# Attention with two banks for the scores of the maxima and three for the key tiles' scores, in place of three and two

## The chip, the core and the metric

The kernel runs on one core of a Trainium2 chip. The metric is the device time of the whole program in microseconds (us). Times before are a median of three runs; the profile is of one more execution.

## What is computed

A graph attention layer over 1250 nodes and 20000 edges is followed by a causal self-attention over the same 1250 rows and a dense mixture of eight experts. The change lies in the self-attention alone, which is, for each of 8 heads of 64 columns:

```
q = _l2norm(q) * scale * qn_g
k = _l2norm(k) * scale * kn_g
scores = jnp.einsum('bhqd,bhkd->bhqk', q, k) * dh ** (-0.5)
causal = jnp.tril(jnp.ones((n, n), bool))
scores = jnp.where(causal, scores, jnp.finfo(scores.dtype).min)
attn = jax.nn.softmax(scores, axis=-1)
o = jnp.einsum('bhqk,bhkd->bhqd', attn, v)
```

## The kernel before, in words

The 1250 rows are padded to 10 tiles of 128. The program is a sequence of blocks: the node projection, the maxima and sums over edges, the projection of the heads (`project_heads`), the attention (`attend`), its output projection (`combine_heads`) and the experts (`run_experts`). Every block names for each engine, in Python, the instructions in order, and semaphores written out by hand tie the engines together. Nothing else schedules them. `attend` holds 24 slots, eight heads by three chunks of queries: chunk 0 is tiles 0 to 3, chunk 1 is tiles 4 to 7, chunk 2 is tiles 8 and 9.

For each head the scores are made twice, by different routes.

- **The scores of the maxima** (`score`, lines 1601 and 1604). For a query tile i the 128 rows of scores against keys 0 to (i+1)*128 are made in pieces of at most 512 columns, one PSUM region of one bank each, with the causal mask added by a small matmul on the diagonal (L1604). VectorE takes the negated maximum of each piece out of PSUM (`maxima`, L1516). There are 18 pieces in a head. I number them 0 to 17 in program order: 0 to 3 belong to chunk 0 (128, 256, 384 and 512 columns), 4 to 11 to chunk 1 (512, 128, 512, 256, 512, 384, 512, 512), and 12 to 17 to chunk 2 (512, 512, 128, 512, 512, 256). Piece n of the whole sequence goes to region n modulo `REGIONS`, and TensorE waits with it until the maximum of piece n - `REGIONS` has been read (`maxed`).
- **The key tiles' scores** (`keys`, L1620 and L1621). For a chunk of queries and a key tile the scores come out transposed, keys on the partitions, with the maximum subtracted by the second matmul. ScalarE takes the exponential out of PSUM (L1481), POOL cuts the diagonal block (L1415), and the weights then multiply the values (`values`, L1636). There are 4, 8 and 10 key tiles in the three chunks. Tile n of the whole sequence goes to bank n modulo 2, and TensorE waits with it until the exponential of tile n - 2 is done (`weighed`).

TensorE's order in a slot is this: for every key tile, the two matmuls of `keys`; then, spread over the tiles by `VALUE_STEPS`, the value products of the slot before; then, spread by `PIECE_STEPS`, the pieces of the chunk two slots ahead; and after the tile given by `TURN_STEP` the transposition of the next chunk's maxima (L1610). VectorE writes the transposed maxima into a row of the moving operand (`max_row`, L1502), after the first one or two maxima of the chunk that is being scored (`ROW_AFTER`). Pieces 0 and 1 of the next head follow key tile 4 of chunk 1, pieces 2 and 3 follow key tile 5; pieces 12 and 13 follow key tile 0 of chunk 0, pieces 14 and 15 follow tile 1, pieces 16 and 17 follow tile 2.

The first head has no slots before it. TensorE makes pieces 0 to 3, turns the maxima, and makes pieces 4 to 11 in one run, while VectorE first stages the head's queries (L1556), then reads the maxima, splits the keys (L1561) between chunk 0 and chunk 1, and clears rows of the second head's operands after chunk 1 with three memsets (`clear_second`, L1526 to L1529). Only then does it come to piece 12.

PSUM has 8 banks here: the regions take banks 0 to 2, `psK` banks 3 and 4, the results `psO` 5 and 6, and `psM` bank 7.

Of the kernel before, what the change touches and what calls it, by code (L numbers as in the profile page):

```python
# [11 lines left out]
ACT = mybir.ActivationFunctionType  # L12
# [45 lines left out]
def build(nc, x, src, dst, Ws, Wb, a_w, a_b, ln_g, ln_b, Wq, Wk, Wv, Wo, qn_g, kn_g,  # L58
          gate_W, gate_b, W1, b1, W2, b2, out):
    ctx = ExitStack()  # L60
    with ctx:
# [56 lines left out]
        with ExitStack() as heads:  # L118
            QT, KT = (heads.enter_context(nc.sbuf_tensor(name, [P, KC, NP], F32)) for name in ("QT", "KT"))
            V = heads.enter_context(nc.sbuf_tensor("V", [P, NT, D], F32))  # L120
            project_heads(nc, sem, carrier, bank, X, S, ident, sums, QT, KT, V, stage, columns, sums_loaded, Wo_parts,
                          [tile[:, KC * D:KC * D + KC * P].rearrange("p (c n) -> p c n", c=KC) for tile in shared],
                          [room[:, NT * ROW + i * D:NT * ROW + (i + 1) * D] for i in range(3)])
            attend(nc, sem, psum, ident, QT, KT, V, OT, sum_rows, stage[1:3], sums_row, inverse_row, weights_ahead, wo_loaded, Wo, masks,
                   [tile[:, i * NP:(i + 1) * NP] for tile in shared for i in range(2)], Wo_parts)
# [1156 lines left out]
def attend(nc, sem, psum, ident, QT, KT, V, OT, sum_rows, stage, sums_row, inverse_row, Wo_raw, wo_loaded, Wo, masks,  # L1282
# [8 lines left out]
    with ctx:  # L1291
        def sb(name, shape, dt=F32):
            return ctx.enter_context(nc.sbuf_tensor(name, shape, dt))

        CQ = 4
        CHUNKS = [range(c, min(c + CQ, NT)) for c in range(0, NT, CQ)]
        REGION, REGIONS = 512, 3
        PIECES = [(c, i, k0, min(k0 + REGION, (i + 1) * P))
                  for c, tiles in enumerate(CHUNKS) for i in tiles for k0 in range(0, (i + 1) * P, REGION)]
        KEYS = [tiles[-1] + 1 for tiles in CHUNKS]  # L1300
        NC, NPC, NK = len(CHUNKS), len(PIECES), sum(KEYS)
        assert NPC % REGIONS == 0 and NK % 2 == 0
        SLOTS = [(h, c) for h in range(H) for c in range(NC)]

        Q = [first_set[0], sb("Qs1", [P, NP], F32R)]
# [5 lines left out]
        PT = [[stage[i][:, k, 0:width[k]] if k < KC else sb(f"PT{i}_{k}", [P, width[k]]) for k in range(NT)] for i in range(2)]  # L1311
# [17 lines left out]
        keyed, weighed, attended, o_read = (  # L1329
            sem("keyed"), sem("exp_done"), sem("attended"), sem("o_read"))  # L1330
# [2 lines left out]
            sem("sums_compact"), sem("sums_inverted_of_head"), sem("inverse_stored"), sem("inverse_spread"), sem("last_inverted"), sem("divided"))  # L1333

        region = [psum[:, n * REGION:(n + 1) * REGION] for n in range(REGIONS)]
        psK = [psum[:, (3 + n) * 512:(4 + n) * 512] for n in range(2)]
        psO = [psum[:, (5 + n) * 512:(6 + n) * 512] for n in range(2)]
        psM = psum[:, 7 * 512:8 * 512]

        def chunk_no(h, c):  # L1340
            return NC * h + c

        def key_no(h, c, kt):
            return NK * h + sum(KEYS[:c]) + kt
# [4 lines left out]
        def halves(h):  # L1349
            b = h % 2  # L1350
            return slice(b * DH, (b + 1) * DH), slice((1 - b) * DH, (2 - b) * DH)
# [15 lines left out]
        with nc.Block() as block:  # L1367
            @block.sync
            def _(sp):
                sp.dma_start(Wo_raw[:, :, :], Wo.rearrange("(c p) n -> p c n", p=P)).then_inc(wo_loaded, 16)  # L1370
                for h in range(H - 1):
                    b = h % 2
                    rows, others = halves(h)
                    sp.wait_ge(o_read, NC * (h + 1))
                    sp.dma_start(sums_row[h:h + 1, :], sum_rows[others.start:others.start + 1, :]).then_inc(sums_stored[b], 16)
                    sp.wait_ge(sums_stored[b], 16 * (h // 2 + 1))
                    sp.dma_start(weight_sums[:, b, :], sums_row[h].rearrange("(p k) -> p k", k=SPREAD)).then_inc(sums_compact, 16)
                    sp.wait_ge(inverted, h + 1)
                    sp.dma_start(inverse_row[h].rearrange("(p k) -> p k", k=SPREAD), weight_sums[:, b, :]).then_inc(inverse_stored, 16)
                    sp.wait_ge(inverse_stored, 16 * (h + 1))  # L1380
                    sp.dma_start(inverse[rows, :], inverse_row[h].partition_broadcast(DH)).then_inc(inverse_spread, 16)
                sp.wait_ge(wo_loaded, 16)

            @block.gpsimd
            def _(pool):
                _, others = halves(0)
                nc.gpsimd.memset(neg_max[0][:, :], 0.0)
                nc.gpsimd.memset(neg_max[1][:, :], 0.0).then_inc(rows_made, 1)
# [62 lines left out]
            @block.scalar  # L1451
            def _(act):
                def results(h, c):
                    rows, others = halves(h)
                    q0, n = CHUNKS[c][0] * P, len(CHUNKS[c]) * P
                    one = slice(others.start, others.start + 1)
                    act.wait_ge(attended, chunk_no(h, c) + 1)
                    if c == 0 and h >= 2:
                        act.wait_ge(sums_stored[h % 2], 16 * (h // 2))
                    nc.scalar.activation(OT[rows, h // 2, q0:q0 + n], psO[chunk_no(h, c) % 2][rows, 0:n], ACT.Copy)  # L1460
                    nc.scalar.activation(sum_rows[one, q0:q0 + n], psO[chunk_no(h, c) % 2][one, 0:n], ACT.Copy).then_inc(o_read, 1)

                def high_weights(i):
                    if i == 0:
                        act.wait_ge(wo_loaded, 16)
                        act.wait_ge(keyed, NK * (H - 1))
                    nc.scalar.activation(Wo_hi[:, i, :], Wo_raw[:, i, :], ACT.Copy).then_inc(wo_hi_ready, 1)

                rows, others = halves(0)
                for q0, q1 in FIRST_COLUMNS:  # L1470
                    nc.scalar.activation(Q[0][rows, q0:q1], QT[rows, 0, q0:q1], ACT.Copy).then_inc(first_staged, 1)
                    nc.scalar.activation(K_hi[0][rows, q0:q1], KT[rows, 0, q0:q1], ACT.Copy).then_inc(first_staged, 1)
                    nc.scalar.activation(K_hi[0][others, q0:q1], KT[rows, 0, q0:q1], ACT.Copy).then_inc(first_staged, 1)
                nc.scalar.activation(QM[0][rows, :], QT[rows, 0, :], ACT.Copy).then_inc(first_staged, 1)
                for s, (h, c) in enumerate(SLOTS):
                    hi = len(CHUNKS[c]) * P
                    for kt in range(KEYS[c]):
                        n = key_no(h, c, kt)
                        lo = max(kt - CHUNKS[c][0], 0) * P
                        act.wait_ge(keyed, n + 1)  # L1480
                        nc.scalar.activation(PT[s % 2][kt][:, lo:hi], psK[n % 2][:, lo:hi], ACT.Exp).then_inc(weighed, 1)  # L1481
                        if s >= 2 and kt == RESULT_STEP[c] and SLOTS[s - 2][0] < H - 1:
                            results(*SLOTS[s - 2])
                        if s == len(SLOTS) - 1 and kt in WO_STEPS:
                            high_weights(WO_STEPS.index(kt))

            @block.vector
            def _(dve):
# [35 lines left out]
                def clear_second():  # L1524
                    _, others = halves(1)
                    nc.vector.memset(QM[1][others, :].bitcast(F32), 0.0)  # L1526
                    nc.vector.memset(K_lo[1][others, :].bitcast(F32), 0.0).then_inc(others_cleared, 1)
                    dve.wait_ge(others_cleared, 1)
                    nc.vector.memset(K_lo[1][others.start:others.start + CQ, :].bitcast(F32), 1.0).then_inc(others_cleared, 1)  # L1529
# [55 lines left out]
            def _(pe):  # L1585
# [26 lines left out]
                def keys(h, c, kt):  # L1612
                    b, first, hi = h % 2, CHUNKS[c][0], len(CHUNKS[c]) * P
                    n = key_no(h, c, kt)
                    lo = max(kt - first, 0) * P
                    if n >= 2:
                        pe.wait_ge(weighed, n - 1)
                    out = psK[n % 2]
                    columns = slice(first * P + lo, first * P + hi)
                    nc.tensor.matmul(out[:, lo:hi], K_hi[b][:, kt * P:(kt + 1) * P], Q[b][:, columns], start=True, stop=False)  # L1620
                    nc.tensor.matmul(out[:, lo:hi], K_lo[b][:, kt * P:(kt + 1) * P], QM[b][:, columns],  # L1621
                                     start=False, stop=True).then_inc(keyed, 1)
# [450 lines left out]
```

## Time and profile before

| | |
|---|---|
| median of three runs | 886.9 us (885.99 to 887.02) |
| the profiled execution's own time | 886.44 us |
| its span | 884.7 us |
| outside the span | 1.7 us |
| mean granted clock of TensorE | 0.942 of full |
| TensorE matmuls busy | 772.5 us (87% of the span) |
| VectorE busy | 493.5 us (56%) |
| ScalarE busy | 331.7 us (37%) |
| the attention block, about | 402 to 612 us of the span |

The span is the time from the first to the last instruction that the profiler saw. Busy time of TensorE includes the time that a matmul stood behind its predecessor, so the ends of matmuls tell more than their starts: when they run without a pause at full clock, a 256-column matmul of `keys` ends 0.12 us after the one before it.

### The profile page before, as it was taken

The page shows a single profiled execution, that of the slowest core. Times are in us where ns is not written, and L with a number is a line of the kernel's source. Part 1 is how long each engine was busy: PE and PEld are TensorE (multiplying, and loading weights), DVE is VectorE, ACT ScalarE, POOL GpSimd, SP SyncE. Part 2 cuts the span into 40 slices and gives each one's busy share as a digit, 9 for nine tenths or more (in the row PEclk, how much of TensorE's full clock was granted, in tenths as well). Part 3 has the DMA queues.
Part 4 walks back from the last instruction along what each step waited for, and adds up shares of the span by engine and source line. Part 5 has one row for each costly group of instructions (what it writes and reads, how often), then busy time and mean ns, then how long its engine had stood idle before and what let it go on. Part 6 is the DMA issues. An engine that isn't in the chain of part 4 may idle for free. (4 is left out here: it accounts for less than half of the span.)

```text
span 884.7 us, 12284 instructions
## 1 busy us (share of the span) xinstructions
PE 772.5 (87%) x4089; PEld 617.4 (70%) x4089; DVE 493.5 (56%) x899; ACT 331.7 (37%) x710; POOL 361.8 (41%) x363
## 2 busy tenths in 40 slices
PE   4950798888887599995999999999999999999998
PEld 3630686676675478873667777777977888888886
DVE  5880677666675877757555666655735223322233
ACT  3421543343341534433445554454441322233221
POOL 1015777777773121105445666511231323444231
PEclk9985899999899699996899999999998999999999
DMA  8526899998985200001000000003030011110003
GB/s 195 190 72 164 248 314 288 310 278 271 319 245 174 98 1 1 0 0 49 0 1 17 16 17 16 16 16 103 9 99 1 1 48 47 47 35 13 0 1 116
DMA packets 53058, 84.84 MB, mean 96 GB/s; under 512 B 22875, under 2 KB 26971, under 8 KB 53008
## 3 DMA queue, kind: packets, MB, share of 16 engines
q0 software_dynamic: 12512, 41.61, 15.4%
q1 hardware_dynamic: 35102, 38.56, 13.8%
q10 hardware_dynamic: 5394, 4.03, 1.6%
q8 instruction: 27, 0.44, 0.2%
q14 instruction: 23, 0.19, 0.1%
HBM read 72.32 MB, written 11.87 MB: 95 GB/s over the span
## 5 line engine op out<-in xcount | busy, mean ns | idle before, releaser
L1992 DVE SCALAR_TENSOR_TENSOR X<-psum,gates,X 128x512 f32<-128x512 f32 x80 | 60.1, 751 | 146.1 <-PE psum L2024 146.1
L973 PE MATMUL psum<-G,onehot 128*128 128x260 f32 x468 | 116.9, 413 | 8.4 <-DVE G L875 8.3
L158 POOL DMA_INDIRECT G<-source_table,sources x109 | 106.3, 975 | 41.3 <-issue 39.7
L973 PEld LDWEIGHTS psum<-G,onehot 128*128 128x128 f32 x468 | 95.3, 206 | 27.0 <-DVE G L875 10.9
L1911 POOL TENSOR_TENSOR hid_lo<-hid,hid_hi 128x1024 fp32r<-128x1024 f32 (+1 forms) x24 | 48.4, 2032 | 135.3 <-ACT hid_hi L1944 135.3
L1941 ACT ACTIVATE hid<-psum,b_col 128x512 f32<-128x512 f32 (+1 forms) x48 | 29.5, 615 | 148.0 <-PE psum L2011 134.7
L1516 DVE TENSOR_REDUCE part_max<-psum 128x1 f32<-128x512 f32 (+1 forms) x112 | 61.5, 581 | 35.6 <-PE psum L1601 25.0
L1636 PE MATMUL psum<-w_stage,Vs 128*128 128x512 f32 (+1 forms) x192 | 72.3, 472 | 0.1
L875 DVE TENSOR_TENSOR G<-G 128x512 f32<-128x512 f32 x109 | 68.6, 695 | 1.2 <-ACT G L917 1.2
L1481 ACT ACTIVATE w_stage<-psum 128x512 f32<-128x512 f32 (+1 forms) x96 | 43.8, 472 | 56.5 <-PE psum L1621 56.1
L960 PE MATMUL psum<-window_rows,onehot_T 128*128 128x16 bf16 (+1 forms) x471 | 14.0, 170 | 47.5 <-DVE onehot_T L849 47.5
L1415 POOL TENSOR_SCALAR_AFFINE_SELECT PT<-PT 128x128 f32<-128x128 f32 x48 | 18.7, 404 | 86.6 <-ACT PT L1481 86.1
L960 PEld LDWEIGHTS psum<-window_rows,onehot_T 128*128 128x128 bf16 (+1 forms) x471 | 13.1, 97 | 51.6 <-issue 32.9
L927 ACT ACTIVATE onehot<-iota_row,relative_targets 128x128 f32<-128x128 f32 x157 | 48.2, 386 | 0.0
L1481 ACT ACTIVATE PT<-psum 128x256 f32<-128x256 f32 (+1 forms) x80 | 30.8, 394 | 45.6 <-PE psum L1621 45.6
L1636 PE MATMUL psum<-PT,Vs 128*128 128x256 f32 (+3 forms) x160 | 44.7, 395 | 0.0
L158 POOL DMA_INDIRECT s_then_sums_then_results<-source_table,sources x40 | 39.3, 982 | 12.2 <-issue 12.2
L2024 PE MATMUL psum<-parts_shared,hid_hi 128*128 128x512 f32 x160 | 42.9, 390 | 0.0
L1601 PE MATMUL psum<-parts_shared 128*128 128x512 f32 (+2 forms) x72 | 33.9, 532 | 8.6 <-DVE part_max L1516 4.9
L2011 PE MATMUL psum<-yT_hi,parts_shared 128*128 128x512 f32 (+1 forms) x192 | 40.6, 354 | 0.0
L1620 PE MATMUL psum<-Qs,K_hi 128*128 128x256 f32 (+1 forms) x88 | 37.9, 433 | 1.4 <-ACT PT L1481 1.2
L973 PE MATMUL psum<-s_then_sums_then_results,onehot 128*128 128x260 f32 (+1 forms) x160 | 36.6, 386 | 2.8 <-DVE s_then_sums_then_results L875 2.8
(290 smaller groups left out, 1764.4 us busy)
## 6 DMA issues: line engine op xcount, KB each, us to landing
w_stage<-in_L_ffn_W_dram SPq DMA_DIRECT2D x16, 512.0 KB, 4.7
targets_row<-target_table SPq DMA_DIRECT2D x12, 416.0 KB, 6.5
held<-sums SPq DMA_DIRECT2D x13, 260.0 KB
sums<-flush SPq DMA_DIRECT2D x13, 260.0 KB, 3.6
source_table<-row SPq DMA_DIRECT2D x10, 260.0 KB, 2.1
sums<-zeros ACTq DMA_DIRECT2D x1, 2600.0 KB, 9.5
QT<-inverse_row SPq DMA_DIRECT2D x7, 320.0 KB, 3.6
out_dram<-X SPq DMA_DIRECT2D x4, 512.0 KB
```

The lines of the kernel that those rows point to most:

```text
L158: nc.gpsimd.indirect_dma_start(G[0:ne, t, :], None, source_table, bass.IndirectOffsetOnAxis(ap=sources[0:ne, n:n + 1], axis=0)).then_inc(g ...
L875: nc.vector.tensor_tensor(by_head(G[u % SETS]), by_head(rows_of(u, k)), G[u % SETS][0:ne, t, D:ROW].rearrange("p (h o) -> p h o", o=1).bro ...
L927: last = nc.scalar.activation(onehot[o][0:ne, t, :], iota_row[0:ne, :], ACT.Abs, bias=relative[0:ne, g * TG + t:g * TG + t + 1], scale=-1.0)
L973: last = nc.tensor.matmul(psN[b][i], onehot[o][0:ne, t, :], G[b][0:ne, t, i * HALF:(i + 1) * HALF], start=(t == 0), stop=(t == nt - 1))
L1481: nc.scalar.activation(PT[s % 2][kt][:, lo:hi], psK[n % 2][:, lo:hi], ACT.Exp).then_inc(weighed, 1)
L1516: nc.vector.tensor_reduce(to, region[s % REGIONS][:, 0:k1 - k0], X_AXIS, ALU.max, negate=True).then_inc(maxed, 1)
L1620: nc.tensor.matmul(out[:, lo:hi], K_hi[b][:, kt * P:(kt + 1) * P], Q[b][:, columns], start=True, stop=False)
L1636: last = nc.tensor.matmul(psO[s % 2][:, lo:hi], Vs[h % 2][:, kt, :], PT[s % 2][kt][:, lo:hi], start=(kt == 0), stop=(kt == KEYS[c] - 1))
L1911: nc.gpsimd.tensor_tensor(hid_lo[:, :, n0:n1], hid[s][:, :, 0:n1 - n0], hid_hi[:, :, n0:n1].bitcast(F32), ALU.subtract).then_inc(hid_lo_re ...
L1992: nc.vector.scalar_tensor_tensor(X[:, t, :], psE[t % NO][:, :], gates[:, t, bass.ds(e, 1)], X[:, t, :], ALU.mult, ALU.add).then_inc(mixed, 1)
L2011: last = nc.tensor.matmul(psH[(FC * s + f) % NB][:, 0:n1 - n0], w[:, c, f * P:(f + 1) * P], y[:, c, n0:n1], start=(i == 0 and c == 0), sto ...
L2024: last = nc.tensor.matmul(psE[t % NO][:, :], h[:, f, rows], w[:, f, :], start=(i == 0 and f == 0), stop=(i == 2 and f == FC - 1))
```

## The change

The number of regions for the scores of the maxima goes from three to two, and the number of banks for the key tiles' scores from two to three. So the regions take banks 0 and 1 and the key tiles' scores banks 2 to 4. The waits follow: piece n waits for the maximum of piece n - 2 in place of n - 3, key tile n waits for the exponential of tile n - 3 in place of n - 2. No instruction is added or dropped, and none changes its place on any engine; what differs are the banks' addresses and the counts that TensorE waits for (piece 2 of the first head now has such a wait, and its third key tile has none).

```diff
-        REGION, REGIONS = 512, 3
+        REGION, REGIONS, BANKS = 512, 2, 3
...
-        assert NPC % REGIONS == 0 and NK % 2 == 0
+        assert NPC % REGIONS == 0
...
-        psK = [psum[:, (3 + n) * 512:(4 + n) * 512] for n in range(2)]
+        psK = [psum[:, (REGIONS + n) * 512:(REGIONS + 1 + n) * 512] for n in range(BANKS)]
...
-                        nc.scalar.activation(PT[s % 2][kt][:, lo:hi], psK[n % 2][:, lo:hi], ACT.Exp).then_inc(weighed, 1)
+                        nc.scalar.activation(PT[s % 2][kt][:, lo:hi], psK[n % BANKS][:, lo:hi], ACT.Exp).then_inc(weighed, 1)
...
-                    if n >= 2:
-                        pe.wait_ge(weighed, n - 1)
-                    out = psK[n % 2]
+                    if n >= BANKS:
+                        pe.wait_ge(weighed, n + 1 - BANKS)
+                    out = psK[n % BANKS]
```

## Rows read from the trace of the kernel before

**Rows 1.** The page's first part: TensorE's busy time.

```profile
PE 772.5 (87%) x4089; PEld 617.4 (70%) x4089; DVE 493.5 (56%) x899; ACT 331.7 (37%) x710; POOL 361.8 (41%) x363
```

**Rows 2.** Busy time by stretch, with granted clock (third column from the end).

```profile
417.97:424.80 6.83, 6.19 (x16) 3.99 (x16) 5.08 (x9) 1.85 (x4) 3.03 (x4) 0.50 0.00 0
424.80:431.63 6.83, 6.44 (x37) 4.85 (x36) 2.77 (x6) 3.53 (x9) 4.70 (x6) 1.00 0.00 0
450.00:473.00 23.00, 22.61 (x117) 16.50 (x115) 13.70 (x24) 11.09 (x26) 11.46 (x17) 1.00 0.01 2
```

**Rows 3.** Waits from 402 to 612 us: us in total, times, longest.

```profile
PEld psum L1601 <- DVE part_max L1516: 11.4, 25, 3.4
...
PEld psum L1620 <- ACT w_stage L1481: 4.6, 16, 0.5
...
PE psum L1620 <- ACT PT L1481: 2.8, 7, 0.4
```

**Rows 4.** VectorE in order of time, first head: start us, us, instruction.

```profile
404.65 1.09 DVE L1516 TENSOR_REDUCE neg_max<-psum 128x1 f32<-128x128 f32 x3
...
405.95 0.69 DVE L1516 TENSOR_REDUCE neg_max<-psum 128x1 f32<-128x512 f32 x1 [0.22 <-PE psum L1604]
...
408.31 0.68 DVE L1502 TENSOR_TENSOR parts_shared<-psum,blocks 4x512 fp32r<-4x512 f32 x1
...
409.02 4.43 DVE L1516 TENSOR_REDUCE part_max<-psum 128x1 f32<-128x512 f32 x8
...
417.70 1.21 DVE L1516 TENSOR_REDUCE part_max<-psum 128x1 f32<-128x512 f32 x2
...
419.42 0.68 DVE L1502 TENSOR_TENSOR parts_shared<-psum,blocks 4x512 fp32r<-4x512 f32 x1 [0.51 <-PE psum L1610]
...
420.13 1.82 DVE L1516 TENSOR_REDUCE part_max<-psum 128x1 f32<-128x128 f32 x4
```

**Rows 5.** TensorE in order of time, first head.

```profile
403.64 0.67 PE L1601 MATMUL psum<-parts_shared 128*128 128x384 f32 x1
...
404.99 0.79 PE L1601 MATMUL psum<-parts_shared 128*128 128x512 f32 x1 [0.56 <-DVE neg_max L1516]
...
418.37 0.80 PE L1601 MATMUL psum<-parts_shared 128*128 128x512 f32 x1 [3.28 <-DVE part_max L1516]
418.96 0.41 PE L1610 MATMUL psum<-ident,neg_max 128*4 128x128 f32 x1
...
420.48 0.58 PE L1601 MATMUL psum<-parts_shared 128*128 128x256 f32 x1 [0.24 <-DVE part_max L1516]
420.86 0.33 PE L1604 MATMUL psum<-mask_q,ident_b 128*128 128x128 bf16 x1
```

**Rows 6.** TensorE, pieces 3 of heads 2 and 3; chunks 1 and 2 meet.

```profile
452.81 0.48 PE L1601 MATMUL psum<-parts_shared 128*128 128x512 f32 x1
...
476.95 0.48 PE L1601 MATMUL psum<-K_hi,Qs 128*128 128x512 f32 x1
...
477.69 0.28 PE L1621 MATMUL psum<-parts_shared 128*128 128x128 f32 x1
478.36 0.36 PE L1620 MATMUL psum<-parts_shared 128*128 128x256 f32 x1 [0.39 <-ACT PT L1481]
```

**Rows 7.** VectorE and ScalarE at the same places.

```profile
452.47 0.40 DVE L1516 TENSOR_REDUCE neg_max<-psum 128x1 f32<-128x256 f32 x1
...
476.84 1.50 DVE L1516 TENSOR_REDUCE neg_max<-psum 128x1 f32<-128x256 f32 x3
...
477.83 0.55 ACT L1481 ACTIVATE PT<-psum 128x256 f32<-128x256 f32 x2 [0.63 <-PE psum L1621]
```

**Rows 8.** TensorE, last head, where chunks 1 and 2 meet.

```profile
597.12 0.28 PE L1621 MATMUL psum<-queries_maxima,K_lo 128*128 128x256 f32 x1
597.53 0.33 PE L1620 MATMUL psum<-Qs,K_hi 128*128 128x128 f32 x1
...
598.92 0.39 PE L1620 MATMUL psum<-Qs,K_hi 128*128 128x256 f32 x1
```

## The prediction

> **What bounds the kernel now.** I read the page's busy times first: TensorE has 87% of the span, far ahead of the others [rows 1]. Then the stretches: in the steady part of the attention TensorE is busy 22.61 of 23.0 us at full clock, with VectorE at 13.7 and ScalarE at 11.1 us [rows 2]. That 22.61 hides pauses, since a matmul waiting behind another counts as busy. The reader should go by ends. So in the steady heads the bound is TensorE's order, and a wait there costs its full length unless nothing follows it. In the first head it is otherwise: there VectorE's maxima come in unbroken runs, eight in 4.43 us [rows 4], and TensorE waits for them, once for 3.28 us [rows 5]. The waits in the whole block say the same: 11.4 us of weight loads for the maxima's pieces wait for VectorE, up to 3.4 us at a time, and 4.6 and 2.8 us of key matmuls wait for ScalarE, at most 0.5 us each [rows 3]. The first kind is what the change makes harder, the second is what it eases. No instruction is added, so all the working is of waits.
>
> **Steady heads, what the third key bank takes away.** Key tile 0 of chunk 2 waits today for the exponential of tile 6 of chunk 1. The last matmul of chunk 1 ends at 477.69 + 0.28 = 477.97, the first of chunk 2 at 478.36 + 0.36 = 478.72 [rows 6]. It streams 256 columns, 0.11 us at 2.4 GHz, so 0.64 us is lost. With a bank more it needs tile 5 and doesn't wait. I also count 0.12 us two tiles later, an estimate: what is left of the same delay after tile 1. Together 0.76 us a head. But tile 1 of chunk 2 now needs tile 6. That exponential starts at 477.83 [rows 7] and is done at about 478.21. A weight load that follows a semaphore begins some 0.05 us later (the 128-column maximum that starts at 404.65 ends at about 404.94, and the piece that waits for it starts at 404.99 [rows 4, 5]) and the stream 0.1 us after that, at 478.38. Unhindered it would stream at about 478.09. So 0.29 us comes back, and the gain is 0.47 us a head.
>
> **Steady heads, what the lost region costs.** Most pieces have room. Piece 3 has not: it must now wait for the maximum of piece 1, which VectorE reads only after `max_row`. In head 3 that maximum (the first of three from 476.84 [rows 7]) ends at about 477.26, while piece 3 starts at 476.95 [rows 6]; with 0.15 us to the stream it runs at 477.41 in place of 477.03, 0.39 us lost. In head 2 the maximum ends at 452.87 [rows 7] and the piece starts at 452.81 [rows 6], 0.16 us lost. Mean 0.28 us. Piece 17, which needs the maximum of piece 16, loses 0.07 or 0.2 us by the same reading, 0.13 in the mean; that is an estimate from the same durations. Sum 0.41 us. Net of gain and cost, 0.05 us a head, so over the seven heads with such a meeting of chunks some -0.4 us. Bounds: nothing of the cost is real, -3.3 us; or the gain is halved by later waits, +1.2 us. I take -0.4.
>
> **Last head.** With no pieces between the key tiles they wait in a row. Ends go from 597.40 (597.12 + 0.28) to 597.86, and to 599.31 [rows 8]; between the first and the last of these stand 5 x 256 and 2 x 128 columns, 0.64 us of stream, in 1.91 us. Of the 1.2 us lost I let ScalarE, which needs about 0.28 us for each 256 columns (two in 0.55 us [rows 7], overlapped), keep 0.5. Gain 0.7 us; bounds 0 and 1.2.
>
> **First head, the largest term.** VectorE's list is not touched, so I replay it with the new waits. A piece from weight load to its end takes 0.79 us at 512 columns, 0.67 at 384, 0.58 at 256, and the mask adds 0.13 [rows 5]; this is at 1.2 GHz.
>
> 1. Piece 2 starts today at 403.64, before any maximum. Now it waits for that of piece 0, 404.94. It ends at 404.99 + 0.69 + 0.13 = 405.81, its maximum at 406.40. Piece 3 follows, ready at 406.48, and its maximum ends at 407.21, where today it ends at 405.95 + 0.69 = 406.64 [rows 4]. Late by 0.56 us, and so are the key split and `max_row` (408.31 becomes 408.87), between which nothing is slack.
> 2. Pieces 4 to 11. Today three regions feed eight maxima back to back, 4.43 us. With two, the maximum of piece n comes at the earliest one round after that of n - 2: 0.05 for the load, 0.79, 0.04 to VectorE and 0.69 for the reading, 1.57 us, in which the small piece between hides. From piece 4 to 10 that is three rounds, and piece 11 adds 0.61: 0.69 + 4.70 + 0.61 = 6.0 us, 1.57 more. VectorE is now 2.1 us late, and behind it stand the three memsets, which nobody on TensorE can overtake: the first maximum of chunk 2, 417.70, moves to 419.8.
> 3. Pieces 12 to 17. Piece 14 is made in today's pause, now it waits for the maximum of 12, at 420.45; piece 15 for that of 13, 421.05, ending at 421.85. The turn (0.2) and `max_row` (0.68) bring VectorE to 422.78, maxima 14 and 15 end at 423.10 and 423.70, piece 16 at 423.94, piece 17 with its mask at 424.28. Today that is 420.86 + 0.33 = 421.19 [rows 5]. So TensorE leaves the first head's pieces 3.1 us late. From there it runs without waits, so nothing absorbs this.
>
> The clock decides how much stays. Today it is 1.2 GHz up to 424.80 and 2.4 GHz after, with TensorE unbroken from 420.48 [rows 2, 5]. If the clock comes back as far behind the unbroken work as today, the 3.1 us stay whole. If it comes back at 424.80 all the same, the 3.6 us that TensorE runs at half speed today shrink to 0.5, worth half of 3.1, and 1.55 us remain. I take the first, because the new waits of 0.6 to 1 us lie right ahead of it. The Trainium skill (TensorE: Matmul & The Clock Gate, Part 1) has the clock follow recent activity of the array; by that too the return would move with the work.
>
> **Sum.** 3.1 - 0.4 - 0.7 = +2.0, and the half-speed pieces between the new waits lie close to another slow stretch, for which I add 0.2: +2.2 us. The later blocks start as late as the attention ends. The profiled execution took 886.44 us, 0.46 below the median of 886.9, so a profile of the changed kernel should show some 888.6 and the median 889.1 us. A change under 0.2% (1.8 us) can't be told from none.
>
> **The rivals.**
>
> - *Forecast as worked out*, +1.8 to +3.2: slower. Chance 0.47.
> - *The clock returns at its old time, or part of the first head's rounds overlap better than replayed*, +0.3 to +1.7, likeliest 1.55 - 0.4 - 0.7 = +0.5. For it: I have one execution's clock only, and in it the clock was already back 3.6 us after piece 17. Against: the new pauses. Chance 0.27.
> - *The clock stays low for longer*, since from 409 to 424 TensorE now never works for long without a pause. If it returns by another 3.1 us later, half of that is lost once more, 1.55 us, +3.8 in all. Slower. Chance 0.12.
> - *The other side, faster.* The steady gain is whole: pieces 3 and 17 cost nothing because VectorE gets to them earlier once TensorE's order shifts, or key tile 1 of chunk 2 doesn't wait. Then seven times 0.47 to 0.76, and 1.2 in the last head, stand against 1.55 to 3.1: -3.3 - 1.2 + 1.55 = -2.9 at best. It decides against my forecast from 0.44 us net a head on. For it: the pause at 478 recurs in each head [rows 6]. The Trainium skill (Perfetto Trace Analysis, Optimization Strategy) reads such a bubble that repeats as a sign of too few PSUM buffers; by that rule alone the steady and the last head would give 7 x 0.76 + 0.7 = 6.0 us, and with 3.1 for the first head the sum would be -2.9. Against: VectorE's `max_row` stands between the maxima of pieces 0 and 1 in every head, and the bank that goes to the keys is missed right there. Chance 0.14.
>
> **The numbers.** Slower by over 0.2% holds the first and third case, 0.58; within 0.2% the second and a little of the fourth, 0.30; faster the rest, 0.12. The range goes from 887.0, most of the second case, to 891.3, past the third.
>
> **What would show it.** In the changed kernel's profile the first run of eight maxima takes about 6 us; piece 15 comes near 421 us; the stretch 424.80 to 428.2 is still at half clock; in the steady heads the 0.39 us pause before key tile 0 of chunk 2 is gone, a shorter one stands before tile 1, and piece 3 waits for VectorE by 0.1 to 0.4 us; a head takes as long as before, within 0.2 us. The forecast is wrong if VectorE's run stays at 4.5 us, if the clock is full by 425, or if the period of a head moves by more than 0.3 us.

## The result, and the profile after

The changed kernel is slower: ratio 1.0053 to the kernel before (95% interval 1.0041 to 1.0066), medians 892.68 us against 887.85 us, eleven runs each. The forecast was 889.1 us, 2.2 more than before, with a range to 891.3. The direction held. The size didn't: 4.8 us between the medians in place of 2.2, and the time lies above the range. About 1 us of the distance to 889.1 is that the kernel before came out at 887.85 here, where the three runs that I had gave 886.9.

The profiled execution has a span of 891.1 us. TensorE is busy for 87% of it, as before [rows 1]:

```profile
PE 776.0 (87%) x4089; PEld 619.2 (69%) x4089; DVE 491.6 (55%) x899; ACT 331.6 (37%) x710; POOL 361.1 (41%) x363
```

VectorE in order of time in the first head, against [rows 4] (start us, us, instruction):

```profile
404.52 0.62 DVE L1516 TENSOR_REDUCE neg_max<-psum 128x1 f32<-128x128 f32 x2
405.72 1.36 DVE L1516 TENSOR_REDUCE neg_max<-psum 128x1 f32<-128x384 f32 x2 [0.58 <-PE psum L1604]
407.23 1.86 DVE L1561 TENSOR_TENSOR parts_shared<-KT,parts_shared 64x1280 fp32r<-64x1280 f32 x1
409.13 0.68 DVE L1502 TENSOR_TENSOR parts_shared<-psum,blocks 4x512 fp32r<-4x512 f32 x1
409.84 0.89 DVE L1516 TENSOR_REDUCE part_max<-psum 128x1 f32<-128x512 f32 x2
411.42 1.02 DVE L1516 TENSOR_REDUCE part_max<-psum 128x1 f32<-128x512 f32 x2 [0.69 <-PE psum L1601]
413.00 1.16 DVE L1516 TENSOR_REDUCE part_max<-psum 128x1 f32<-128x512 f32 x2 [0.56 <-PE psum L1601]
414.58 1.29 DVE L1516 TENSOR_REDUCE part_max<-psum 128x1 f32<-128x512 f32 x2 [0.42 <-PE psum L1601]
...
420.11 1.21 DVE L1516 TENSOR_REDUCE part_max<-psum 128x1 f32<-128x512 f32 x2
```

The unbroken run of eight maxima has become four pairs with a wait for TensorE between them. From 409.84 to 414.58 + 1.29 = 415.87 it lasts 6.03 us in place of 4.43. TensorE at the same time, against [rows 5]:

```profile
404.87 0.69 PE L1601 MATMUL psum<-parts_shared 128*128 128x384 f32 x1 [1.11 <-DVE neg_max L1516]
...
420.78 0.33 PE L1601 MATMUL psum<-parts_shared 128*128 128x128 f32 x1 [3.19 <-DVE part_max L1516]
...
421.37 0.80 PE L1601 MATMUL psum<-parts_shared 128*128 128x512 f32 x1 [0.19 <-DVE part_max L1516]
...
423.48 1.18 PE L1601 MATMUL psum<-parts_shared 128*128 128x512 f32 x2 [0.67 <-DVE part_max L1516]
424.46 0.33 PE L1604 MATMUL psum<-mask_q,ident_b 128*128 128x128 bf16 x1
```

Pieces 2, 14, 15 and 16 wait as the replay had it. Piece 17 and its mask end at 424.79, against 421.19. What follows it runs at half clock for longer than before. Busy time by stretch, with the granted clock third from the end, against [rows 2]:

```profile
424.58:431.40 6.82, 6.50 (x15) 3.79 (x15) 2.40 (x4) 2.07 (x4) 5.71 (x3) 0.50 0.00 0
431.41:434.80 3.39, 3.22 (x21) 2.41 (x19) 1.56 (x4) 1.67 (x3) 0.59 (x2) 1.00 0.00 0
```

The clock was back 3.6 us after piece 17 before, and comes back 6.6 us after it now.

In head 3, where chunks 1 and 2 meet, against [rows 6]:

```profile
482.52 0.49 PE L1601 MATMUL psum<-K_hi,Qs 128*128 128x512 f32 x1 [0.17 <-DVE neg_max L1516]
...
483.27 0.28 PE L1621 MATMUL psum<-parts_shared 128*128 128x128 f32 x1
483.39 0.33 PE L1620 MATMUL psum<-parts_shared 128*128 128x256 f32 x1
483.56 0.28 PE L1621 MATMUL psum<-parts_shared 128*128 128x256 f32 x1
483.85 0.39 PE L1620 MATMUL psum<-parts_shared 128*128 128x256 f32 x1
```

Piece 3 now waits for VectorE. The reader should again go by ends: the first matmul of chunk 2 ends at 483.72, 0.17 us after the last of chunk 1 (483.55), where that step was 0.75. Tile 1 ends at 484.24, 0.40 after its predecessor's 483.84, of which 0.11 is its own stream: 0.29 us came back, as worked out.

In the last head, against [rows 8]:

```profile
601.98 0.28 PE L1621 MATMUL psum<-queries_maxima,K_lo 128*128 128x256 f32 x1
...
603.07 0.28 PE L1620 MATMUL psum<-Qs,K_hi 128*128 128x256 f32 x1
```

The same seven matmuls that took 1.91 us from end to end now take 603.35 - 602.26 = 1.09.

For the comparisons below I give four times of each profile. They are in us, each from one profiled execution, and all are counted from the weight load of piece 0 of the first head: the end of piece 17 with its mask; the first key tile of head 1 (I call this the first head's time); the mean of the six head periods that follow; and the end of the last value product.

| | piece 17 ends | head 1 begins | a head | attention ends |
|---|---|---|---|---|
| before | 18.38 | 37.46 | 24.14 | 208.29 |
| after | 22.10 | 42.87 | 24.06 | 212.47 |

So the first head costs 5.41 us, the six heads give back 0.50, the last 0.73; in the attention block 4.18 us are lost.

### The profile page after: what moved, and what is told of

It reads as the page before. It is cut to its first block and busy times, and to the rows that moved or that the text cites. A ratio compares the mean times of both kernels' runs of the same rounds, so it can differ in the third digit from the quotient of the medians.

```text
span 891.1 us, 12284 instructions
## 1 busy us (share of the span) xinstructions
PE 776.0 (87%) x4089; PEld 619.2 (69%) x4089; DVE 491.6 (55%) x899; ACT 331.6 (37%) x710; POOL 361.1 (41%) x363
## 5 line engine op out<-in xcount | busy, mean ns | idle before, releaser
L2024 PE MATMUL psum<-parts_shared,hid_hi 128*128 128x512 f32 x160 | 42.9, 390 | 0.0
L1620 PE MATMUL psum<-parts_shared 128*128 128x256 f32 (+1 forms) x88 | 38.3, 440 | 0.1
```

The costliest lines, as they stand in the source:

```text
L2024: last = nc.tensor.matmul(psE[t % NO][:, :], h[:, f, rows], w[:, f, :], start=(i == 0 and f == 0), stop=(i == 2 and f == FC - 1))
```

## The experiments

Every kernel here has one more edit against the kernels above: VectorE's loop in `combine_heads` is written out in Python. The first two kernels have nothing but that edit, and are the base for the others. Every ratio is to the kernel before, timed beside it, with its 95% interval; times within the attention are of one profile each.

**The two kernels with the loop written out.**

> The kernel before, with VectorE's loop of combine_heads written out in place of a hardware loop (every kernel of mine has this). Expected: the time of the kernel before, ratio 0.998 to 1.002. From the first piece of the attention to the first key tile of head 1: 37.5 us; a steady head 24.14 us. If the written-out loop matters (VectorE isn't the bound there), the ratio tells by how much all the others have to be corrected.

> The changed kernel, with the same written-out loop. Expected: the ratio of the changed kernel, 1.004 to 1.007. First head (first piece to first key tile of head 1) 41 to 43 us, a steady head 24.06 us, last head 0.8 us shorter than before. A rival: half of the loss arose behind the attention, where the clock fell once more in the profile of the changed kernel; then it should recur here, the same place at half clock, and be gone if it was chance.

Measured: ratios 0.9988 (0.9974 to 1.0001) and 1.0048 (1.0029 to 1.0066). The times within the attention are as in the pair without the edit: 37.51 and 42.95 us for the first head, 24.14 and 24.06 us a head, the end at 208.35 and 212.59 us. The profile of the changed kernel had lost 2.4 us more behind the attention, with a short stretch at half clock there. In this second profile of it that is gone: of 4.17 us over the whole span from piece 0 on, the attention has 4.24.

**Two regions and two key banks.**

```diff
-        REGION, REGIONS, BANKS = 512, 2, 3
+        REGION, REGIONS, BANKS = 512, 2, 2
```

> Two regions and two key banks, one bank idle: the loss of the region without the gain of the key bank. My theory (first head's waits plus the late clock cost it all, in the steady heads gain and loss nearly cancel): first head as in the changed kernel, 41 to 43 us; steady head 24.14 + 0.41 = 24.55 us; last head as before, no 0.8 us gain. In all +8 to +9 us, ratio 1.009 to 1.010. Rival A (the third key bank itself costs something, by where its bank lies or by the shifted exponentials): not slower than the changed kernel. Rival B (the lost region costs nothing in the steady heads, the key bank gains nothing): steady head 24.1, ratio as the changed kernel.

Measured: ratio 1.0085 (1.0062 to 1.0109). First head 42.66 us, a head 24.51 us, from head 7 to the end 26.06 us (26.00 before, 25.28 after). The terms are as my theory had them: the third key bank does give 0.45 us a head, and the missing region takes 0.37. The sum is a little smaller than my +8 to +9 us: the attention ends 7.44 us later than in the base, and the ratio is just below 1.009. Both rivals are out. Both waits stand in one head of this profile of TensorE:

```profile
486.27 0.49 PE L1601 MATMUL psum<-K_hi,Qs 128*128 128x512 f32 x1 [0.17 <-DVE neg_max L1516]
...
487.69 0.35 PE L1620 MATMUL psum<-parts_shared 128*128 128x256 f32 x1 [0.39 <-ACT PT L1481]
```

**Three banks for pieces 0 to 11 of the first head.** A key bank serves as a region until the first key tiles need it.

```diff
+        FIRST_PIECES, FIRST_REGIONS = 12, 3
...
+        def region_of(g):
+            n = g % FIRST_REGIONS if g < FIRST_PIECES else g % REGIONS
...
-        psK = [psum[:, (REGIONS + n) * 512:(REGIONS + 1 + n) * 512] for n in range(BANKS)]
+        psK = [psum[:, (REGIONS + (n + 1) % BANKS) * 512:(REGIONS + 1 + (n + 1) % BANKS) * 512] for n in range(BANKS)]
```

> The changed kernel, but pieces 0 to 11 of the first head, which end before any key tile is made, still rotate over three banks (the third is a key bank that is not yet in use); from piece 12 on two regions and three key banks. My theory: the run of eight maxima is back to 4.4 us, only pieces 14 to 17 wait more, 1 to 1.5 us; first head 38.5 to 39.5 us if the clock returns as far behind the work as before; steady heads 24.06; in all -0.4 to +0.8 us against before, ratio 0.9995 to 1.001. Rival (the loss is not in the first run of the maxima but in pieces 12 to 17 and the clock behind them): first head 40 us or more, ratio 1.003 or more. Rival (loss behind the attention): ratio stays at 1.005.

Measured: ratio 1.0008 (0.9989 to 1.0027). VectorE's run is whole again in its order of time:

```profile
408.57 4.44 DVE L1524 TENSOR_REDUCE part_max<-psum 128x1 f32<-128x512 f32 x8
```

Piece 17 ends at 19.57 us, 1.19 later than before, and the first head takes 39.53 us. That is just above my 39.5; 1.2 us of the 2.0 are the end of piece 17, the rest comes behind it, where the clock came back 4.9 us after piece 17, against 3.7 in the base.

**The whole first head over three banks.** All 18 pieces, and its first four key tiles over two banks; the change applies from there on. The excerpt is against the kernel just above, and the waits follow the banks.

```diff
-        FIRST_PIECES, FIRST_REGIONS = 12, 3
+        FIRST_PIECES, FIRST_REGIONS, FIRST_TILES = NPC, 3, 4
...
+        def key_bank(n):
+            k = 3 + n % 2 if n < FIRST_TILES else REGIONS + (n - 3) % BANKS
+            return psum[:, k * 512:(k + 1) * 512]
```

> The changed kernel, with all 18 pieces of the first head over three banks and its first four key tiles over two; from key tile 4 of the sequence on, two regions and three key banks. It undoes the change in the first head alone. My theory (all the loss is there): first head 37.5 us as before, piece 17 ends 18.4 us after the first piece's start, steady head 24.06, last head 0.8 us shorter, attention -1.3 us in all; ratio 0.997 to 1.000. Rival (something is lost in the steady heads or behind the attention too): ratio 1.002 or more.

Measured: ratio 0.9997 (0.9985 to 1.0009). First head 37.82 us, a head 24.06 us, the attention ends at 207.45 us, 0.9 before the base. With the change undone in the first head alone, the loss is gone. The gain is smaller than the 1.3 us that I expected: piece 17 ends at 17.98 us, earlier than in the base, but the clock is back only 5.4 us after it in this profile, against 3.7 in the base, though the first head has all its three regions.

**`max_row` ahead of the maximum of piece 0**, in the changed kernel and in the kernel before.

```diff
-        ROW_AFTER = [1, 2, 2]
+        ROW_AFTER = [0, 2, 2]
```

> The changed kernel with VectorE's max_row of chunk 2 ahead of the maximum of piece 0 of the next head in place of behind it (ROW_AFTER 0 for chunk 0). My theory: piece 3 waits in the steady heads only because max_row stands between the maxima of pieces 0 and 1, so its 0.39 and 0.13 us are gone; steady head 24.06 - 0.27 = 23.8 us, seven heads -1.9 us; first head unchanged at 42.9 us. Ratio against before 1.0025 to 1.004. Rival (the wait only moves, to key tile 6 or to piece 17): steady head still 24.0 to 24.1 us.

> The kernel before with max_row ahead of the maximum of piece 0. A control: with three regions piece 3 waits for the maximum of piece 0 only, so my theory expects nothing, steady head 24.14 us, ratio 0.998 to 1.001. If it is faster here too, the gain of the same edit in the changed kernel (0.25 us a head) wasn't the wait for the lost region.

Measured: with two regions, ratio 1.0029 (1.0014 to 1.0043), a head 23.80 us in place of 24.06. With three, ratio 1.0001 (0.9989 to 1.0012), a head 24.13 us. Piece 3, in the profile with two regions, no longer waits, because `max_row` is done 0.6 us before the first maximum:

```profile
479.45 0.42 DVE L1502 TENSOR_TENSOR parts_shared<-psum,blocks 4x256 fp32r<-4x256 f32 x1 [2.68 <-PE psum L1610]
480.48 0.67 DVE L1516 TENSOR_REDUCE neg_max<-psum 128x1 f32<-128x128 f32 x2 [0.61 <-PE psum L1604]
```

```profile
481.06 0.42 PE L1601 MATMUL psum<-K_hi,Qs 128*128 128x384 f32 x1
481.33 0.23 PE L1604 MATMUL psum<-mask_q,ident_b 128*128 128x128 bf16 x1
481.37 0.48 PE L1601 MATMUL psum<-K_hi,Qs 128*128 128x512 f32 x1
```

The first block is VectorE, the second TensorE. The control excludes that the edit is good by itself. The ratio is no measure of the row alone, though. I had expected the first head unchanged at 42.9 us, and it took 41.70: piece 17 ends at 22.10 us as in the base of this kernel, but the clock was back 5.0 us after it and not 6.8. Of the 2.83 us by which the attention ends earlier (209.76 against 212.59), the first head has 1.25.

**The pause filled**, in the changed kernel ahead of piece 14, in the kernel before ahead of piece 15. The added products go to a bank that is not in use yet.

```diff
+                    for _ in range(10 if h == 0 and s == 14 else 0):
+                        nc.tensor.matmul(psO[1][:, :], K_hi[0][:, 0:P], Q[0][:, 0:512], start=True, stop=True)
```

> The changed kernel, with ten matmuls of 512 columns, whose result nobody reads, ahead of piece 14 of the first head, in the pause of 3.2 us in which TensorE waits for the memsets. They add work and keep TensorE's array busy, so that the clock is not at 1.2 GHz behind the pause. My theory (half to a third of the first head's loss is the clock, which returns 6.6 us behind piece 17 in place of 3.6): no stretch at half clock behind the pause; first head 42.9 less 3 to 4.5 us, 38.5 to 40 us; ratio against before 0.999 to 1.001. Rival (the loss is the waits alone): first head 42 us or more, since added work can't help.

> The kernel before with the same ten matmuls, ahead of piece 15, which is where it waits in that pause. My theory: the clock stays at 2.4 GHz here too, first head 37.5 less 2 to 3 us, 34.5 to 35.5 us; ratio 0.997 to 0.998. The difference to the changed kernel with filled pause is then what the waits alone cost: 3.7 us or a little less, where it is 5.4 us with the clock's part. Rival (the clock plays no part in the difference): 5.4 us remain between the two.

Measured: ratios 1.0021 (1.0008 to 1.0034) and 0.9979 (0.9968 to 0.9991). With more work for TensorE, the attention ends earlier in both kernels: at 209.90 us in place of 212.59, and at 205.99 in place of 208.35. In the changed kernel the ratio fell from 1.0048 to 1.0021; in the kernel before, its step from 0.9988 to 0.9979 is no larger than the intervals. In the changed kernel, TensorE in order of time:

```profile
417.13 2.47 PE L1591 MATMUL psum<-parts_shared 128*128 128x512 f32 x10
420.56 0.33 PE L1603 MATMUL psum<-parts_shared 128*128 128x128 f32 x1 [0.96 <-DVE part_max L1516]
...
422.86 0.98 PE L1603 MATMUL psum<-parts_shared 128*128 128x512 f32 x2 [0.86 <-DVE part_max L1516]
...
424.05 0.73 PE L1622 MATMUL psum<-parts_shared 128*128 128x512 f32 x1
```

Its first head falls from 42.95 to 40.28 us, that of the kernel before from 37.51 to 35.15. I had expected the difference between the two to shrink to the waits, 3.7 us. It is 5.1, and the changed kernel's ratio missed my 0.999 to 1.001. The rows show what is left: the pause is filled, but the waits ahead of pieces 15 and 16 (0.86 us before the latter) remain, and the matmul at 424.05 takes 0.73 us where its counterpart in the other kernel of the pair takes 0.45 at full clock. So the clock still fell once behind them, which it didn't in the kernel before, where the waits ahead of pieces 15 and 17 were 0.98 and 0.62 us. The busy time by stretch of the changed kernel shows it in the mean:

```profile
421.00:434.00 13.00, 11.71 (x51) 8.22 (x52) 7.06 (x14) 5.35 (x12) 7.43 (x9) 0.87 0.00 0
```

Of the 5.1 us, the end of piece 17 has 3.72 (21.45 against 17.73), and 1.4 come after it. The forecast of this pair missed. That the clock has a part in the loss it does show: each kernel's first head got shorter (by 2.67 and 2.36 us), most of it behind piece 17 (2.02 and 1.71), where its stretch at half clock shrank or went.

**The memsets moved**, behind the first head's maxima of chunk 2: in the kernel before; with the two other edits in the changed kernel; and in the one that keeps three banks for the whole first head.

```diff
                 maxima(*SLOTS[1])
-                clear_second()
...
                         stage(h + 1)
+                    if s == 0:
+                        clear_second()
```

> The kernel before, with only the three memsets moved. My theory: the pause of 3.3 us goes, piece 17 ends at 14.5 to 15 us in place of 18.4, first head 34 to 35.5 us, steady head 24.14 as before; ratio 0.996 to 0.998. Rival (VectorE's 4 us of memsets are missed elsewhere, or the clock eats the gain): first head 37 us, ratio 1.000.

> Two regions and three key banks with three edits: pieces 0 to 11 of the first head over three banks, max_row ahead of piece 0's maximum, and the three memsets for the second head moved behind the first head's maxima of chunk 2, so that piece 12's maximum doesn't stand behind them. My theory: first head 37.5 less 1 to 3 us (the pause of 3.3 us goes, pieces 14 to 17 still wait for each other), steady head 23.8 us, last head -0.8; in all -4 to -6 us against before, ratio 0.993 to 0.996. Rival (with two regions the pieces behind the moved memsets wait for VectorE just as long): first head 39 us, ratio 0.998.

> As the run above, with max_row ahead of the maximum of piece 0 and the three memsets behind the first head's maxima of chunk 2. My theory: piece 17 ends at 14.5 us, since neither the pause nor the waits between pieces 14 and 17 are left; first head 33.5 to 35 us; steady head 23.8; last head -0.8: attention -5.5 to -7 us; ratio 0.992 to 0.994, a little below the run with the three edits (0.9953), whose pieces 14 to 17 still waited. Rival (the clock then stays low for longer, because the work comes earlier in its slow stretch): first head 36 us, ratio 0.995.

| | ratio | piece 17 ends | head 1 begins | a head | attention ends |
|---|---|---|---|---|---|
| before, memsets late | 0.9965 (0.9952 to 0.9977) | 14.92 | 35.06 | 24.14 | 205.89 |
| three edits, pieces 0 to 11 over three | 0.9953 (0.9935 to 0.9972) | 15.53 | 35.84 | 23.80 | 203.89 |
| three edits, first head over three | 0.9929 (0.9908 to 0.9950) | 14.21 | 33.37 | 23.80 | 201.44 |

Every forecast range holds here but one, the first head of the last, which is just below 33.5 us. The last is the fastest kernel of the study, median 880.53 us. Its VectorE goes from the eight maxima to those of chunk 2 and has the memsets behind them:

```profile
410.43 4.43 DVE L1528 TENSOR_REDUCE part_max<-psum 128x1 f32<-128x512 f32 x8
...
415.50 1.29 DVE L1528 TENSOR_REDUCE part_max<-psum 128x1 f32<-128x512 f32 x2 [0.45 <-PE psum L1615]
...
421.36 1.12 DVE L1538 MEMSET queries_maxima<- 64x1280 f32 x1 [0.22 <-issue]
```

Against the second row of the table, the first head gains 2.5 us: 1.3 by the end of piece 17, and 1.2 after it, where its profile has no more half clock.

## Why the prediction missed

**What held.** The replay of the first head: pieces 0 to 3 later by 0.57 us (0.56 forecast), the run of eight 6.03 us (6.0). The steady heads: the pause before key tile 0 gone, 0.29 us back before tile 1, piece 3 waiting behind `max_row`, and a net of 0.08 us a head (0.05). The last head: 0.73 us gained (0.7). The two experiments with `ROW_AFTER` and the one with two and two banks show these terms one by one, and the one with the whole first head over three banks shows that nothing else costs more than its interval, 0.12%.

**The step that failed: the clock in the first head.** I put the return of the clock as far behind piece 17 as before, 3.6 us, and so kept the lateness whole and added nothing. It came back 6.6 us behind. TensorE worked 3.0 us longer at 1.2 GHz, worth half of that, 1.5 us. I had this case as a rival (clock low for longer, +3.8), with 0.12 only, though I had written down the reason: with two regions TensorE pauses among the pieces 14 to 17 where it paused less before. The attention of the changed kernel ends 4.18 us later, 0.4 from that rival's figure. None of my three signs against the forecast came, so they could not tell of this miss.

How much later the clock comes back is not settled by one profile. In the first three rows of this table the first head is that of the kernel before, in the last four it has two regions throughout. Kernels that change the first head in other ways are left out. Times are in us:

| profile | piece 17 ends | clock back | behind piece 17 |
|---|---|---|---|
| before | 18.38 | 21.98 | 3.6 |
| base of before | 18.38 | 22.10 | 3.7 |
| before, `max_row` first | 18.38 | 21.91 | 3.5 |
| first head over three banks | 17.98 | 23.39 | 5.4 |
| after | 22.10 | 28.72 | 6.6 |
| base of after | 22.10 | 28.91 | 6.8 |
| two and two | 22.10 | 27.34 | 5.2 |
| after, `max_row` first | 22.10 | 27.11 | 5.0 |

All four profiles with two regions have the clock back later behind piece 17 than the three of the kernel before, by 1.3 to 3.3 us. Half of that is 0.7 to 1.6 us. But among the four piece 17 ends at the same time, and the return still differs by 1.8 us; and the fourth row is late with three regions. So the added pauses make a late return likely, and the 1.5 us of the profile after lie near the upper end of what it costs. Neither the end of piece 17 nor that of the last pause fixes the time of the return: in the kernel before the last pause ahead of it ended at 17.66 us, 4.3 before the return, in the fourth row at 17.27, 6.1 before it. The Trainium skill (TensorE: Matmul & The Clock Gate, Part 1) has the clock follow how busy the array was lately. The traces agree so far: the clock came back later where pauses were added, and the filled pause shortened the stretch at half clock.

**A term left out: VectorE and POOL.** The key split between chunk 0 and chunk 1, a subtraction on VectorE, took 1.86 us now. I had said that nothing is slack there, but kept its length. VectorE and POOL in order of time, before:

```profile
406.79 1.48 DVE L1561 TENSOR_TENSOR parts_shared<-KT,parts_shared 64x1280 fp32r<-64x1280 f32 x1
...
407.17 1.69 POOL L1404 COPY Vs<-V 128x640 f32<-128x640 f32 x1
```

and POOL after (the split of this profile stands at 407.23 above):

```profile
407.04 0.72 POOL L1404 COPY Vs<-V 128x640 f32<-128x640 f32 x1
407.82 2.39 POOL L1423 CAST Qs<-QT 64x1280 fp32r<-64x1280 f32 x1
```

Before, the split began at 406.79 and POOL's copy, which came second, took 1.69 us. Now the split is 0.4 us later and the copy came first; it took 0.72, and the split took 0.38 us more. The Trainium skill (SBUF — State Buffer, SBUF: two separate sides) says that a VectorE instruction with two inputs in SBUF contends with a GpSimd (POOL) one that reads SBUF, and that who comes first blocks the other. The rows agree: in each case the later one is long, 1.69 or 1.86 us, and the cast that followed took 2.39 us, where it took 1.25 before. This cost 0.38 us in the chain. Pieces 12 to 17 cost 0.2 us more than replayed. So the waits were 3.72 us in place of 3.1.

The same meeting comes once more behind piece 17, and I overlooked it. In the profile before, POOL's masking of the diagonal block starts ahead of VectorE's next subtraction, and TensorE doesn't wait for it:

```profile
422.00 0.29 POOL L1415 TENSOR_SCALAR_AFFINE_SELECT w_stage<-w_stage 128x128 f32<-128x128 f32 x1 [1.41 <-ACT w_stage L1481]
...
422.17 1.49 DVE L1493 TENSOR_TENSOR Qs<-QT,Qs 64x1280 fp32r<-64x1280 f32 x1
```

In the profile after, VectorE starts 0.04 us ahead of the masking, the masking takes 1.60 us, and the first value products wait for it:

```profile
425.56 1.49 DVE L1493 TENSOR_TENSOR Qs<-QT,Qs 64x1280 fp32r<-64x1280 f32 x1
...
425.60 1.60 POOL L1415 TENSOR_SCALAR_AFFINE_SELECT w_stage<-w_stage 128x128 f32<-128x128 f32 x1 [2.01 <-ACT w_stage L1481]
...
427.35 1.19 PE L1636 MATMUL psum<-w_stage,Vs 128*128 128x512 f32 x1 [0.32 <-POOL w_stage L1415]
```

This wait of 0.2 to 0.3 us stands in six of the seven profiles with two regions for pieces 12 to 17 of the first head (not in the one with the filled pause), and in none of the seven others. It is also one more pause of TensorE ahead of the clock's return.

**The sum.** Waits up to piece 17 3.72, clock 1.5, steady heads -0.50, last head -0.73, and 0.2 more between piece 17 and head 1, for which the wait for POOL's masking is the only new one there: 4.2 us, against 2.2. Of the half-speed work between the new waits, for which I had added 0.2, nothing is seen apart from this. One slip in the rivals decides nothing: "-2.9 at best" on the other side takes 0.47 us a head; with its own 0.76 the best would be -5.0.

**The bubble that repeats.** It went from 0.64 us to 0.06 with a third bank. But all eight banks are given out: the bubble returned in part, as 0.29 us at the next tile, and the bank was missed elsewhere, so the time went the other way. The Trainium skill (Perfetto Trace Analysis, Optimization Strategy) says that a gap that repeats can mean too little SBUF or PSUM for the next tile. The trace agrees for the gap itself, not for the time as a whole.

**What stays open.** The medians differ by 4.8 us and the attention by 4.2. The rest is within the intervals. Why the clock's return differs by 1.8 us among profiles with the same work up to piece 17 is open too. The first profile after had 2.4 us more behind the attention, from a slow stretch that the second one lacks; four of the twelve profiles of the experiments have a stretch there too, of kernels faster and slower than before. All five are of kernels with three key banks, of which there are eight profiles; the six profiles with two key banks have none. So it may be more than chance, and no run here settles it.

## What to carry to other kernels

When banks move from one rotation to another, replay the start of the block by itself. In the steady heads the trade was nearly even, 0.45 us gained and 0.37 lost in each; in the first head one engine's unbroken run fed all others, and there two buffers in place of three cost 1.6 us on eight pieces. Ask too whether the lost bank could be lent: it was free exactly while it was missed. And when a change adds pauses to TensorE ahead of a return of its clock, give the late return a larger share than one profile of the kernel before suggests: here it came 1.3 to 3.3 us later behind the same piece.

## What the runs showed of the hardware

Ten added matmuls in a pause of 3.2 us shortened the first head by 2.67 us in the changed kernel (42.95 to 40.28) and by 2.36 us in the one before (37.51 to 35.15). The stretch at half clock behind the pause went from 10.2 to 3.4 us in the first and from 6.8 us to none in the second.

The same instructions up to piece 17 left the clock low for 5.0 to 6.8 us behind it, in four profiles.

VectorE's subtraction of two SBUF tensors and POOL's copy block each other by turns: 1.48 and 0.72 us for whichever came first, 1.86 or 1.69 us for whichever came second. POOL's masking of a 128x128 block took 0.29 us when it started 0.17 us ahead of such a subtraction, and 1.60 us when it started 0.04 us behind one.
